# Constant products as TensorE filler in the first step of a Newton-Schulz kernel

**Profiler page.** The page is one execution under the profiler, slowest core; times in us unless marked ns, Lnnn a source line. Parts: engine busy times, 40 slices in busy tenths (PEclk is TensorE's granted clock), DMA queues, the critical chain, the costliest instruction groups (busy, mean ns, idle before and its releaser), DMA issues.

```text
span 332.5 us, 9301 instructions; the slowest of 8 cores (325.3 to 332.5 us)
## 1 busy us (share of the span) xinstructions
PE 319.6 (96%) x2752; PEld 317.0 (95%) x2752; DVE 243.2 (73%) x531; ACT 211.3 (64%) x498; POOL 175.1 (53%) x145
## 2 busy tenths in 40 slices
PE   7969998999999999999999999999999999999994
PEld 6959998999999999999999999999999999999994
DVE  3577998969598987699879988696879247514724
ACT  3262798558927598747976497758974552855070
POOL 0031373214999568656787458657975644804100
PEclk9967999999999999999999999999999999999999
DMA  6970021301446733873366633834374434231205
GB/s 172 252 208 2 4 55 41 82 18 33 96 99 161 204 93 94 191 192 97 82 149 170 174 91 83 196 73 100 87 162 109 104 83 110 68 77 43 86 3 126
DMA packets 47104, 35.48 MB, mean 107 GB/s; under 512 B 5456, under 2 KB 38224, under 8 KB 47056
## 3 DMA queue, kind: packets, MB, share of 16 engines
q1 hardware_dynamic: 47056, 34.89, 41.6%
HBM read 8.39 MB, written 8.39 MB: 50 GB/s over the span
## 4 chain that ended last, share of the span: by engine, by line
PE 70%; SPq 12%; issue 6%; DVE 5%; DMA 4%; POOL 2%; DVEq 0%; ACT 0%; POOLq 0%; ACTq 0%
PE bank L1396 62%; SPq L401 11%; PE bank L1391 4%; DMA p_n<-blocks_p 2%; SPq L397 1%; PE bank L1411 1%; DVE blocks_a L938 1%; PE bank L1497 1%; DMA x_sb<-x 1%; DMA a_t<-blocks_a 1%; POOL w_n L472 1%; POOL p_n L485 1%; DVE stats L830 0%; DVE p_t L981 0%; ACT a_n L601 0%
## 5 line engine op out<-in xcount | busy, mean ns | idle before, releaser
L485 POOL TENSOR_TENSOR p_n<-blocks_p,eye_pd 32x512 f32<-32x512 f32 x48 | 60.9, 1270 | 38.2 <-DVE blocks_p L938 32.7
L472 POOL TENSOR_TENSOR a_n<-a_n,eye_p 128x512 f32<-128x512 f32 x31 | 39.0, 1275 | 54.4 <-DVE blocks_a L938 32.6
L1396 PE MATMUL bank<-p_n,p_t 128*128 128x128 f32 x512 | 62.5, 278 | 3.0 <-DMA p_n<-blocks_p 1.5
L1396 PEld LDWEIGHTS bank<-p_n,p_t 128*128 128x128 f32 x512 | 59.9, 194 | 4.2 <-issue 4.1
L472 POOL TENSOR_TENSOR w_n<-w_n,eye_p 128x512 f32<-128x512 f32 x32 | 39.9, 1275 | 17.2 <-DVE blocks_w L938 9.1
L601 ACT ACTIVATE a_n<-x_sb,a_bias,a_scale 128x128 f32<-128x128 f32 x116 | 46.1, 484 | 1.4 <-DVE a_bias L885 0.7
L505 POOL TENSOR_TENSOR x_sb<-x_sb,y_t 128x512 f32<-128x512 f32 x28 | 34.9, 1278 | 22.7 <-ACT y_t L653 22.5
L1023 DVE SCALAR_TENSOR_TENSOR p_t<-bank,eye 128x512 f32<-128x512 f32 x32 | 21.4, 685 | 24.4 <-PE bank L1396 24.0
L635 ACT ACTIVATE v_t<-bank 128x512 f32<-128x512 f32 x32 | 19.1, 596 | 29.4 <-PE bank L1396 29.4
L653 ACT ACTIVATE y_t<-bank,out_scale 128x128 f32<-128x128 f32 x112 | 29.6, 392 | 11.6 <-PE bank L1396 11.6
L623 ACT ACTIVATE y_t<-bank 128x512 f32<-128x512 f32 x32 | 18.6, 595 | 27.3 <-PE bank L1396 27.0
(11 more groups left out here) (88 smaller groups left out, 574.0 us busy)
## 6 DMA issues: line engine op xcount, KB each, us to landing
x_sb<-x SPq DMA_DIRECT2D x32, 256.0 KB, 6.0
out<-x_sb SPq DMA_DIRECT2D x31, 256.0 KB, 3.5
p_n<-blocks_p SPq DMA_DIRECT2D x120, 64.0 KB, 2.0
a_t<-blocks_a SPq DMA_DIRECT2D x84, 64.0 KB, 2.0
w_t<-blocks_w SPq DMA_DIRECT2D x72, 64.0 KB, 2.4
out<-x_sb SPq DMA_DIRECT2D x2, 128.0 KB, 2.8
```

What stands on the lines that cost most here:

```text
L472: return nc.gpsimd.tensor_tensor(tile[:, bs(b)], tile[:, bs(b)], on_batch(eye_p1), ALU.add)
L485: return nc.gpsimd.tensor_tensor(dst[rows, i], blocks_p[rows, i], eyes, ALU.add)
L1396: ins = nc.tensor.matmul(into[:, i], lhs_t(m), rhs(m), start=True, stop=True)
```

**Starting point.**

| what | value |
|---|---|
| time of the profiled execution | 334.08 us |
| its span, on the slowest core (core 0) | 332.5 us |
| TensorE busy | 319.6 us, 96% |
| VectorE, ScalarE, GpSimd busy | 243.2, 211.3, 175.1 us |
| granted clock of core 0, 16 to 18, 18 to 20, 20 to 28, 28 to 30 us | 1.00, 0.57, 0.50, 0.87 |
| `sum_w` filled on VectorE | 1.16 us, for 0.17 us |
| first nine unit transposes on TensorE | from 2.02 us, 2.15 us |

**Task.**

```python
A2 = A.reshape(b_s * c, n_c, n_c)            # A = _gn(x): 16 groups of two channels
normA = jnp.sqrt(jnp.sum(A2 * A2, axis=(1, 2)))
Y = A2 / normA[:, None, None]
Z = jnp.broadcast_to(I, A2.shape)
for _ in range(5):
    T = 0.5 * (3.0 * I - jnp.matmul(Z, Y))
    Y = jnp.matmul(Y, T)
    Z = jnp.matmul(T, Z)
sA = Y * jnp.sqrt(normA)[:, None, None]
return x + sA.reshape(b_s, c, n_c, n_c)
```

**Patch.** The unit transposes go. In their place stand products of `sum_w` with itself, from the moment `sum_w` is filled, and further ones stand before `pn(0, 0)`, `pp1(0, 0)` and `pn(0, 1)`. Each group is written to the bank that the next real product claims, and waits for that bank. The diff is complete.

```diff
-            def keep_warm(times):
+            def keep_busy(times, kind, s, b=0):
+
+                into = claim(kind, s, b)
                 for _ in range(times):
-                    nc.tensor.transpose(bank[BANKS - 1][:, 0], eye[:], eye[:])
-
+                    nc.tensor.matmul(into[:, 0], sum_w[:], sum_w[:], start=True, stop=True)
+
+            pe.wait_ge(consts_ready, 1)
+            keep_busy(11, "at", 0)
             pe.wait_ge(eye_ready, 1)
             pe.wait_ge(consts_ready, 3)
             every = range(BATCHES)
-            keep_warm(9)
             at(0, 0)
-            keep_warm(2)
+            keep_busy(2, "mean", 0)
             mean_product(0)
+            keep_busy(1, "at", 0, 1)
             at(0, 1)
-            keep_warm(2)
+            keep_busy(2, "mean", 1)
             sq_product(0)
             mean_product(1)
             at(0, 2)
-            keep_warm(4)
+            keep_busy(3, "at", 0, 3)
             sq_product(1)
             at(0, 3)
-            keep_warm(11)
+            keep_busy(6, "mean", 2)
             mean_product(2)
             aa(0, 0)
             sq_product(2)
+            keep_busy(8, "pn", 0, 0)
             pn(0, 0)
+            keep_busy(7, "pp1", 0, 0)
             pp1(0, 0)
             aa(0, 1)
+            keep_busy(7, "pn", 0, 1)
             pn(0, 1)
             aa(0, 2)
             mean_product(3)
```

**Effect.** The edit saved 1.2% of the run time.

The changed kernel took 329.44 us (median of 4 runs, 329.05 to 329.70), the kernel before 334.09 us beside it: a ratio of 0.988, 95% interval 0.986 to 0.991. The profiled execution has a span of 328.2 us on its slowest core, 332.5 before.

A forecast was written before the change was run, and what follows sets the result against it. TensorE's own path was taken to bound the kernel. 326.6 + 2 + 1 = 329.6 us of span, plus 1.6 for time over span, less some for the earlier clock: 330.2 us, 326.0 to 335.5 in 8 of 10 cases.

The forecast's parts named there:

- faster was held the likeliest: Chances given: 0.65 faster by over 0.5%, 0.15 within 0.5%, 0.20 slower by over 0.5%.
- half clock in the first step: Core 0's clock falls near 19 us and returns near 28 us, losing 3.4 us; fillers hold it on most cores.
- a cost of 1 us: Before the first tile: 11 products delay it up to 2.5 us, earlier full clock repays most, 1 us left over.
- what sticks out of the three waits: Later gaps of 1.15, 0.95 and 0.95 us: fillers of 2.1, 1.8 and 1.8 us overrun by some 2.5, nearer 2.
- The other way out: Start: clock no earlier, some 4 us more before 15 us, one core loses clock later: 337 us; slower 0.20.
- The base: Whole span: the slowest core comes to core 5's 326.6 us plus what the filler costs.
- the 1.6 us between span and time: Added to the 329.6 us span: the profiled execution's time is 1.6 us over its span.
- for the earlier clock: Last term of the sum: "less some" after adding 1.6 to 329.6 us, giving 330.2 us.
- A gain in the first step: After the first 26 us TensorE waits for almost nothing, so a first-step gain or delay reaches the end nearly whole.

The follow-up runs named there:

- the first group alone: The changed kernel with only the first 11 products, the earlier unit transposes put back and no filler in the later gaps: 333.44 us, ratio 1.000.

**Why the prediction was right, and which term was wrong.**

The kernel took 329.44 us where 330.2 was forecast, and faster was held the likeliest. The cause named, half clock in the first step, was the right one; how near the number came is partly luck, as several terms were off and their errors cancelled.

**The main cause: TensorE no longer drops to half clock in the first step, on any of the eight cores profiled, and its first products come sooner; it takes both.** TensorE's granted clock before fell from full (2.4 GHz) to half (1.2 GHz) near 18.3 us on core 0, right behind a wait of 1.15 us for VectorE, and came back near 28.5 us. (The forecast put the fall near 19 us. The next wait, 0.94 us up to 20.02, came when the clock was already down.) In 25 executions of the kernel before, 77 of 200 cores had a mean clock under 0.99, the mark of such a long fall; a shorter one stays above it, as on core 2 of the profile before (0.995), where four products took 2.04 us at 16.27. The 77 spans averaged 331.6 us, those of the other cores 328.2, and the slowest core, which is the time, was one of the 77 kind in every one of the 25. After the change it was 0 of 32 cores. With the early filler alone, and so without the products in the three later waits, the fall was back on 46 of 72 cores and the time was 334.2 us, as before. On core 0 the stretch that had lain in the half clock went from 14.62 to 11.53 us, 3.09 us; the forecast took 3.4 for it. Holding the clock was needed but not enough: with the later filler alone the slowest core averaged 331.3 us, 1.1 less than before, and the early filler on top of it brought the other 3.5, to 327.8.

**The wrong term: the early filler was booked as a cost of 1 us and was a gain, 1.9 us on core 0 and 1.1 in the mean of the eight cores.** The prediction saw that 11 products ahead of the first tile would delay it by up to 2.5 us, and hoped an earlier full clock would pay most of that back. The delay was 1.65 us on core 0 (6.15 against 4.50), as a product in a row took 0.43 us at half clock and not 0.51. The four transposes of that tile took 0.60 us in place of 1.09, and everything up to the first `aa` (the first product of the scaled matrix) ran at that pace: it started at 13.44 us on core 0 against 15.36. With the 11 early products alone and everything later as before, the full pace was there before 8 us on all eight cores. Before, TensorE worked at the half pace until 13 to 15 us on seven of the eight cores, and core 2 had the full pace from 6 us on. The short wait for x ahead of the first tile (0.32 us on core 0) is not what kept the pace down: cores 1, 6 and 7 had no such wait and the same half pace. What did, the narrow mean products in between or something else, was not isolated.

**The later filler costs less than forecast.** Two us were taken for what sticks out of the three waits. From the first `aa` to the transposes of the second batch of p_t, core 0 after took 22.16 - 13.44 = 8.72 us, and core 5 before, at full clock, 22.12 - 14.53 = 7.59: 1.1 us. A product in a row takes 0.22 us there (seven of them fill the 1.57 us from 17.24 to 18.81), not the 0.26 that was used.

The other way out that the forecast named, no earlier full clock and some 4 us more, did not come. Its 4 us was also low by the forecast's own figures: 25 products of 0.51 us in place of 28 transposes of 0.24 us, started 0.6 us sooner, are some 5.5 us.

**The base was too low.** The forecast took one undisturbed core, 326.6 us, as what every core would reach. Cores of the kernel before with a mean clock of 0.99 or more average 328.2 us in 25 executions; 326.6 was a lucky one. That error made up for part of the other two: 326.6 + 3 = 329.6 us of span was forecast, and 328.2 measured on the profiled execution's slowest core. With the 1.6 us between span and time the forecast's terms give 331.2, 1.8 too high. The 1.0 us taken off "for the earlier clock" came from no working, and it is what brought the forecast within 0.8 us.

**No gain is proven for either half alone, and both together are worth 1.2%.** Early filler alone: ratio 1.000 (0.997 to 1.003). Later filler alone: 0.998 (0.995 to 1.001). Both: 0.988. The time is the slowest of eight cores, and each half leaves ways for a core to be slow. With the early half alone the clock still falls. With the later half alone the clock holds in the first step on most cores (3 of 72 had a mean under 0.99), but the first `aa` starts anywhere from 11.9 to 15.7 us, and the slowest core of its profile also waited 2.02 us for a transfer near 253 us and lost the clock there for a while. The average core gained 2.4 us by the change (329.5 to 327.1), the slowest one 4.6 (332.4 to 327.8): nearly half of the gain is that the cores now agree. The core that had been quickest became slower, 325.3 to 327.8 us.

**The kind of filler did not matter.** The change put products of a constant in place of unit transposes. The Trainium skill, "TensorE: Matmul & The Clock Gate", section "Part 4: PE-mode transpose", says that transpose mode doesn't count as TensorE being busy in the same way, and that the full clock doesn't engage for it. No run here bears that out: with every filler product replaced by two unit transposes, which take as long as the product, the first tile ran at the full pace at 5.86 us after nothing but transposes, no core had a long fall later (0 of 56 with a mean clock under 0.99), and the time was 330.0 us, ratio 0.989 (0.986 to 0.993). That pace at the first tile was seen on five of eight cores, and on all from the second tile on. The measurement decides. The product's one advantage, that its constant is there earlier (1.47 against 1.91 us), is within the noise.

**A gain in the first step does not reach the end whole.** The prediction took it that after 26 us TensorE waits for almost nothing. With the early filler alone the cores that kept the clock started `aa` sooner and ended no sooner (mean 328.4 us, 328.2 before): core 5 started it 1.7 us sooner and by 249 us had waited that away, 1.32 us of it for a single transfer. With both parts it went the other way. Core 0 gained another 1.0 us with unchanged work, as its wait of 1.13 us for a_t's transfers at 54 us is gone. That wait, near 50 us, stood on all eight cores of the kernel before (0.46 to 1.13 us) and on all eight with the early part, the later part or the first group alone (0.22 to 1.34 us), and on none with both parts, of products or of transposes (with transposes, seven cores waited 0.30 to 0.87 us near 63 us in its place). Why it goes only with both was not tested.

**What to carry to other kernels.**

When a kernel's time is that of the slowest of several cores, look at the spans and clocks of all cores over several executions before pricing a change: here 77 of 200 fell to half clock, which cost each of them some 3 us, and that core was the time in 25 of 25 executions. TensorE's first waits are worth filling with work that needs no data, both before the first tile and in the short waits behind it, since for either alone no gain was proven here. Then look for the waits for transfers further on, which can take back what an earlier start wins. Keep the filler close to the length of the wait; here about 1.1 us of it lies on the path. Products of a constant and transposes of the unit matrix did equally well here.

**What the hardware showed that was not expected.**

The granted clock of the profile is no proof of the pace at the start. On core 0 of the kernel before, the windows from 0 to 18 us all have 1.00. Yet the four transposes at 4.50 us took 1.09 us, as long as the four at 24.72 us under a granted 0.50, and four at full pace take 0.60. The duration of a known instruction showed the half clock, and the record didn't. The Trainium skill, "TensorE: Matmul & The Clock Gate", section "Part 1: The HAM clock gate", names half clock, 1.2 GHz, as the default state that activity releases, and warns that the clock's events in traces are unreliable on trn2; these rows agree with both. Windows of the kernel before, core 0:

```profile
4.00:6.00 2.00, 1.68 (x9) 1.53 (x8) 0.77 (x2) 0.00 (x0) 0.00 (x0) 1.00 0.83 239
...
24.00:26.00 2.00, 1.28 (x6) 1.31 (x7) 1.66 (x5) 1.73 (x5) 0.13 (x1) 0.50 0.06 19
```

The same wait of 1.15 us cost one core the clock and left another alone: with the early filler alone, core 6 fell to 0.50 right behind it, and core 5 kept the full pace through it and the next, of 0.95 us (mean clock 0.998, span 326.9 us). And more cores fell where the start was quicker and the later waits stayed open: 38% of the cores before (77 of 200), 64% with the early filler alone (46 of 72), 61% with the first group alone (49 of 80).
